# Result fetches that wait for the input's own slot count, and ten contexts added inside the expert loop

## The diff under test

Two things change. First, fetches 6, 7 and 8 wait for values that are read from a small table on the chip. DVE makes that table right behind the slot table (`final_waits`): for the levels 28, 30 and 32 tiles and each slot j from 67 to 78 it holds 16 x (j // 12), and 16 more if `ends` of that level is above j. SP reads 24 of these numbers into registers behind its first 12 loads, and waits for them ahead of the fetches. The constant table `kc` gets 24 more columns for this. The waits for all of slots 67 to 78 that were spread over the three fetches stand behind SP's last store.

Second, the additions are dealt out anew. Groups 0 to 4 (ten contexts) are added by DVE inside the loop, each as four additions of 128x256 (two halves, two results), in the steps that `ADD_AT` lists; SP stores them. Group 5 is added by TensorE, copied and stored by ACT. Groups 6, 7 and 8 stay with DVE behind the loop; ACT stores 6, SP stores 7 and 8.

```diff
-TAIL_PE = (0, 1)
-TAIL_DVE = (2, 3, 4, 5, 6, 7, 8)
-TAIL_OUT = (2, 3, 0, 1, 6)
-TAIL_SP = (4, 5, 7, 8)
+LOOP_ADDS = (0, 1, 2, 3, 4)
+TAIL_PE = 5
+TAIL_DVE = (6, 7, 8)
+ADD_AT = (58, 59, 61, 62, 64, 65, 67, 68, 70, 71, 73, 74, 76, 77, 79, 80, 81, 81, 82, 82)
+FINAL = {6: 3, 7: 4, 8: 5}
...
+            sp.wait_ge(s_fin, 1)
+            last = {}
+            for n, i in enumerate(FINAL):
+                last[i] = {}
+                for j in range(NS - UN, COVER[FINAL[i] - 1]):
+                    k = n * UN + j - (NS - UN)
+                    last[i][j] = sp.value_load(fin[0:1, k:k + 1], min_val=16 * (j // UN), max_val=16 * (j // UN + 1))
             scattered(1)
...
-            for j in range(NS - UN, COVER[2]):
-                sp.wait_ge(d_y[j % UN], 16 * (j // UN + 1))
+            def landed(i):
+                for j in range(NS - UN, COVER[FINAL[i] - 1]):
+                    sp.wait_ge(d_y[j % UN], last[i][j])
...
+            landed(6)
             fetch(6)
-            for j in range(COVER[2], COVER[3]):
-                sp.wait_ge(d_y[j % UN], 16 * (j // UN + 1))
+            landed(7)
             fetch(7)
-            for j in range(COVER[3], NS):
-                sp.wait_ge(d_y[j % UN], 16 * (j // UN + 1))
+            landed(8)
             fetch(8)
-            for i in TAIL_SP:
+            for i in LOOP_ADDS:
+                store_added(i)
+            for i in (7, 8):
...
+            for j in range(NS - UN, NS):
+                sp.wait_ge(d_y[j % UN], 16 * (j // UN + 1))
             sp.wait_ge(d_o, 16 * len(TAIL))
...
+            def final_waits():
+                reach = se[0:1, 1, :].rearrange("p (k e) -> p k e", e=NE)[:, LV - len(FINAL):LV, NE - 1:NE].to_broadcast([1, len(FINAL), UN])
...
+                ch.sync(dve.tensor_tensor(finf[:].rearrange("p (k j) -> p k j", j=UN), reach, at, ALU.is_gt))
+                dve.scalar_tensor_tensor(out=fin[:].rearrange("p (k j) -> p k j", j=UN),
+                                         in0=finf[:].rearrange("p (k j) -> p k j", j=UN), scalar=16.0, in1=base,
+                                         op0=ALU.mult, op1=ALU.add).then_inc(s_fin, 1)
...
+            def add_rows(n):
+                i, b, k = LOOP_ADDS[n // 4], n // 2 % 2, n % 2
+                c, w = TAIL[i]
+                o = X[:, (c + b) * CL:(c + b + 1) * CL, :]
+                rows = landing(c, w)[:, b * CL:(b + 1) * CL, k, :]
+                if k:
+                    dve.wait_ge(s_l1, n // 2 + 1)
+                else:
+                    dve.wait_ge(d_yl[i], 16)
+                dve.tensor_tensor(o, rows, o, ALU.add).then_inc(s_l2 if k else s_l1, 1)
...
+                run(j)
+                for n, at in enumerate(ADD_AT):
+                    if at == j:
+                        add_rows(n)
```

More of the change, by code:

```diff
@@ L94 @@
 K_HL = K_SB + 2 * NB
-KW = K_HL + NE
+K_FIN = K_HL + NE
+K_FINB = K_FIN + UN
+KW = K_FINB + UN
 WARM = 9
@@ L195, in build @@
         padr = sb("padr", [1, NE], I32)
+        fin = sb("fin", [1, len(FINAL) * UN], I32)
+        finf = sb("finf", [1, len(FINAL) * UN])
         sS = sb("sS", [P, 2, NB, GW])
@@ L243, in build @@
         r_f, r_fs = sem("r_f"), sem("r_fs")
+        s_fin, s_l1, s_l2 = sem("s_fin"), sem("s_l1"), sem("s_l2")
         p_gate = sem("p_gate")
@@ L347, in _, with store_added @@
                     fetch(FETCH[j])
-            for j in range(NS - UN, COVER[2]):
-                sp.wait_ge(d_y[j % UN], 16 * (j // UN + 1))
+            def landed(i):
+                for j in range(NS - UN, COVER[FINAL[i] - 1]):
+                    sp.wait_ge(d_y[j % UN], last[i][j])
+            def store_added(i):
+                c, w = TAIL[i]
+                sp.wait_ge(s_l2, 2 * LOOP_ADDS.index(i) + 2)
+                sp.dma_start(out_v[:, c:c + w, :],
+                             X[:, c * CL:(c + w) * CL, :].rearrange("p (c b) e -> p c (b e)", b=CL)).then_inc(d_o, 16)
+            landed(6)
             fetch(6)
-            for j in range(COVER[2], COVER[3]):
-                sp.wait_ge(d_y[j % UN], 16 * (j // UN + 1))
+            landed(7)
             fetch(7)
-            for j in range(COVER[3], NS):
-                sp.wait_ge(d_y[j % UN], 16 * (j // UN + 1))
+            landed(8)
             fetch(8)
-            for i in TAIL_SP:
+            for i in LOOP_ADDS:
+                store_added(i)
+            for i in (7, 8):
                 c, w = TAIL[i]
@@ L683, in _ @@
             slots()
+            final_waits()
             tally(2)
@@ L747, in dense_six @@
                 add_z(6)
-            steps(run, {0: dense_six, 1: lambda: add_z(7)})
+            def add_rows(n):
+                i, b, k = LOOP_ADDS[n // 4], n // 2 % 2, n % 2
+                c, w = TAIL[i]
+                o = X[:, (c + b) * CL:(c + b + 1) * CL, :]
[5 more added lines that the diff above has]
+                dve.tensor_tensor(o, rows, o, ALU.add).then_inc(s_l2 if k else s_l1, 1)
+            for j in range(-1, NS + 4):
+                if j == 0:
+                    dense_six()
+                if j == 1:
+                    add_z(7)
+                run(j)
+                for n, at in enumerate(ADD_AT):
+                    if at == j:
+                        add_rows(n)
             for n, i in enumerate(TAIL_DVE):
@@ L894, in _ @@
             steps(run)
[L895 to L905, removed]
+            c, w = TAIL[TAIL_PE]
+            act.wait_ge(r_f, 1)
+            act.activation(X[:, c * CL:(c + w) * CL, :].rearrange("p t e -> p (t e)"), PS[:, 0, :], ACT.Copy).then_inc(r_fs, 1)
+            act.wait_ge(r_fs, 1)
+            act.dma_start(out_v[:, c:c + w, :],
+                          X[:, c * CL:(c + w) * CL, :].rearrange("p (c b) e -> p c (b e)", b=CL)).then_inc(d_o, 16)
+            c, w = TAIL[TAIL_DVE[0]]
+            act.wait_ge(s_f2, 1)
+            act.dma_start(out_v[:, c:c + w, :],
+                          X[:, c * CL:(c + w) * CL, :].rearrange("p (c b) e -> p c (b e)", b=CL)).then_inc(d_o, 16)
         @block.tensor
@@ L1149, in _ @@
             pe.wait_ge(r_xl, NS)
[L1150 to L1156, removed]
+            c, w = TAIL[TAIL_PE]
+            pe.wait_ge(d_yl[TAIL_PE], 16)
+            at = PS[:, 0, :].rearrange("p (t e) -> p t e", e=P)
+            pe.matmul(at, ident, X[:, c * CL:(c + w) * CL, :], start=True, stop=False)
+            pe.matmul(at, ident, landing(c, w)[:, :, 0, :], start=False, stop=False)
+            pe.matmul(at, ident, landing(c, w)[:, :, 1, :], start=False, stop=True).then_inc(r_f, 1)
 def constants():
@@ L1178, in constants @@
     k[:, K_STEP + NE - 1:K_STEP + (LV - 1) * NE:NE] = 1 - NE
+    k[0, K_FIN:K_FIN + UN] = np.arange(NS - UN, NS)
+    k[0, K_FINB:K_FINB + UN] = np.arange(NS - UN, NS) // UN * 16
     kf = k[:, K_FOLD:K_FOLD + P]
```

2 lines of the change are left out of this document (added).

## The program it belongs to

```python
logits = xf @ gate_w + gate_b
scores = softmax(logits)
top_vals, top_idx = top_k(scores, 2)
cw = (one_hot(top_idx, 16) * top_vals[..., None]).sum(axis=1)
h = einsum('td,edh->teh', xf, w1) + b1
g = einsum('td,edh->teh', xf, w3) + b3
y = einsum('teh,ehd,te->td', silu(h) * g, w2, cw) + cw @ b2
z = silu(xf @ sw1 + sb1) * (xf @ sw3 + sb3) @ sw2 + sb2
out = x + attention + y + z
```

## The kernel as it stood

| what | value |
|---|---|
| time, median of 3 runs | 278.04 us (278.0 to 278.57) |
| span of the profiled execution, first to last instruction | 223.0 us |
| the rest of the median, around that span | 55.0 us |
| PE busy | 211.6 us (95%) |
| DVE busy | 176.6 us (79%) |
| POOL busy | 151.4 us (68%) |
| ACT busy | 118.3 us (53%) |
| TensorE's mean granted clock, of full speed | 0.982 |

### Its profile

One profiled execution on the slowest core, in us unless ns is written; L12 is line 12 of the kernel. 1 busy time (PEld: TensorE's weight loads), 2 busy tenths in 40 slices (PEclk: granted clock), 3 DMA queues, 4 the chain that ended last, 5 costly groups with the idle time before them and its releaser, 6 DMA issues.

```text
span 223.0 us, 4869 instructions
## 1 busy us (share of the span) xinstructions
PE 211.6 (95%) x1317; PEld 168.5 (76%) x1317; DVE 176.6 (79%) x493; ACT 118.3 (53%) x338; POOL 151.4 (68%) x171
## 2 busy tenths in 40 slices
PE   7989989999999999999799999999999999999980
PEld 6755569665478676446799999999999998999830
DVE  5999894988987988999467777777777776777694
ACT  2357896513313353343267666676766665676420
POOL 8216457777777777777647777777777777677730
PEclk9999996999999999999999999999999999999996
DMA  5999942111244754121103434434343469566578
GB/s 181 344 329 441 240 110 68 56 66 53 93 148 145 266 149 118 53 66 56 59 31 98 129 94 124 119 102 125 101 118 100 123 220 328 139 191 184 153 228 278
DMA packets 27579, 33.59 MB, mean 151 GB/s; under 512 B 4818, under 2 KB 23506, under 8 KB 27202
## 3 DMA queue, kind: packets, MB, share of 16 engines
q1 hardware_dynamic: 21620, 22.09, 34.5%
q0 software_dynamic: 4576, 9.91, 13.1%
q10 hardware_dynamic: 1360, 1.31, 1.8%
HBM read 18.95 MB, written 14.33 MB: 149 GB/s over the span
## 4 chain that ended last, share of the span: by engine, by line
PE 46%; issue 20%; DVE 14%; POOL 10%; DMA 5%; ACT 3%; SPq 0%; POOLq 0%
POOL ydram L431 10%; PE PS L994 9%; PE PS L961 6%; PE PS L962 6%; PE PS L1121 4%; PE PS L1142 4%; PE PS L971 3%; PE PS L949 3%; DVE XR L458 2%; DMA ydram<-fw 2%; PE PS L930 2%; DVE X L757 2%; DMA fw<-xslot 2%; DVE X L755 2%; PE PS L980 2%
## 5 line engine op out<-in xcount | busy, mean ns | idle before, releaser
L431 POOL DMA_INDIRECT ydram<-fw x79 | 75.7, 958 | 28.1 <-issue 24.8
L422 POOL DMA_INDIRECT xslot<-XR,idx x64 | 61.6, 963 | 23.6 <-issue 16.8
L1142 PE MATMUL PS<-fw 89*128 (+1 forms) x316 | 48.4, 275 | 0.1
L1142 PEld LDWEIGHTS PS<-fw 89*128 89x128 f32 (+1 forms) x316 | 41.3, 190 | 0.6 <-issue 0.5
L739 DVE TENSOR_TENSOR prod<-prod,PS 128x176 f32<-128x176 f32 x79 | 26.7, 338 | 18.7 <-ACT prod L887 18.3
L887 ACT ACTIVATE prod<-PS 128x176 f32<-128x176 f32 x79 | 25.1, 318 | 17.4 <-PE PS L1121 17.4
L883 ACT ACTIVATE rxh<-PS 128x128 fp32r<-128x128 f32 x79 | 21.9, 278 | 20.6 <-PE PS L1111 20.6
L1121 PE MATMUL PS<-w13h,rxh 128*128 x79 | 32.2, 407 | 0.2 <-DVE rxl L735 0.2
L891 ACT ACTIVATE fw<-PS 88x256 f32<-88x256 f32 x79 | 30.0, 380 | 0.6 <-PE PS L1131 0.6
L743 DVE TENSOR_SCALAR fw<-PS,fw 128x128 f32<-128x128 f32 x79 | 27.7, 351 | 1.4 <-PE PS L1142 1.4
L735 DVE TENSOR_TENSOR rxl<-PS,rxh 128x128 fp32r<-128x128 f32 x79 | 23.0, 291 | 6.0 <-ACT rxh L883 0.9
(11 more groups left out here) (146 smaller groups left out, 336.3 us busy)
## 6 DMA issues: line engine op xcount, KB each, us to landing
fw<-xslot SPq DMA_DIRECT2D x79, 72.0 KB, 1.9
fw<-in_w SPq DMA_DIRECT2D x1, 2816.0 KB, 16.3
X<-in_x SPq DMA_DIRECT2D x8, 256.0 KB, 6.3
XR<-ydram SPq DMA_DIRECT2D x4, 512.0 KB, 4.9
fw<-in_w SPq DMA_DIRECT2D x1, 1536.0 KB, 17.7
xnT<-ydram SPq DMA_DIRECT2D x3, 512.0 KB, 3.8
out<-X ACTq DMA_DIRECT2D x5, 256.0 KB, 2.4
ydram<-fw POOLq DMA_INDIRECT x79, 2.5
```

The costliest lines, as they stand in the source:

```text
L422: pool.indirect_dma_start(xslot, bass.IndirectOffsetOnAxis(ap=idx[:, k, t:t + 1], axis=0), XR[:, t, :], None).then_inc(d_sc[k][h][q], 16)
L431: pool.indirect_dma_start(ydram, bass.IndirectOffsetOnAxis(ap=RX[:, v, TOK:TOK + 1].bitcast(I32), axis=0), yb[:, v, :], None).then_inc(d_y ...
L1142: ins = pe.matmul(PS[:, 6 + b, 0:P], raT[0:n, b, k * P:(k + 1) * P], w2[0:n, bass.ds(e * 2 * P + k * P, P)], start=(k == 0), stop=(k == 1))
```

## Expected

DVE's additions, 8.3 us behind the loop, were taken as the bound, the last fetch close behind. -3.37 + 0.20 - 0.10 = -3.27 us gave span 219.7 and, with 55.0 us around it, 274.8 us; range 274.1 to 276.6.

## Measured

The kernel now needs 1.1% less time.

The changed kernel takes 276.81 us in the median of 20 runs, the kernel before 278.02 us in 20 runs beside it. The comparison leaves out runs that are lengthened by some us, 13 of the changed kernel's 20 among them, and gives a ratio of **0.9888 [0.9848, 0.9928]**, 3.1 us less (2.0 to 4.2), where the means of all 20 runs lie 1.5 us apart with an uncertainty of 1.4. The forecast of 274.8 us is a ratio of 0.9884. All three intervals hold 0.988, and the last one holds 1 as well.

A forecast was written before the change was run, and what follows sets the result against it.

The forecast's parts named there:

- Two limits, one behind the other: At the end: DVE's additions, 8.3 us behind the loop, and the last fetch, starting at 216.01; moving only one leaves the other.
- The additions: DVE behind the loop: 4.93 us of additions instead of 8.30, so 3.37 us less.
- The last store: At the span's end: four of nine stores leave earlier, so 0.10 us less, at most 0.4.
- The loop: Steps 58 to 77: fourteen additions there cost 0.20 us, between 0 and 0.4.
- 0.2%: Whole kernel: 0.56 us is about what a measurement can tell from no change.
- 55.0 us lie around the span, which I carry over unchanged: Outside the profiled span: timed median 278.04 less span 223.0 leaves 55.0 us, the same after the change.
- The loop's reserve: DVE in the loop: about 0.28 us free in each 1.26 us step to take in additions.
- one of the signs of being wrong: Steps 58 to 77: TensorE waiting for L735 or L739 would show the forecast wrong.
- Each addition waits behind POOL's scatter: Rival, steps 58 to 77: mean wait 0.36 us per addition, 0.9 us slower in all, 279.0 us; chance 0.07.
- The fetch doesn't come earlier: Rival, last fetch: table or register waits hold it to 216.01, gain only 0.35 us, 277.7 us; chance 0.07.
- The stores crowd: Rival, DMA at the end: 2.8 MB ends at 219.4, span 220.2, 2.8 us gained, 275.2 us or later; chance 0.09.
- The loop gives some back: Rival, loop: each of 14 additions costs TensorE 0.05 to 0.2 us, 0.7 to 2.8 us return, 275.3 to 277.4; chance 0.17.

The follow-up runs named there:

- All three intervals: Changed kernel against the kernel before, compared three times: 0.9888 [0.9848, 0.9928], 0.9816 [0.9731, 0.9900] and 0.9974 [0.9871, 1.0077].
- the second profile of before: The kernel before, profiled again with no edit: 279.72 us, span 277.9 us.
- the first of after: Profile of the changed kernel from its first comparison with the kernel before: time 279.08 us, span 277.3; ratio 0.9888.
- the third profile: The changed kernel unedited, run a third time beside the kernel with 53 useless additions: ratio to the kernel before 0.9974 [0.9871, 1.0077].
- the first page: The profile of the kernel before that the prediction was made from: span 223.0 us, median of timed runs 278.04 us.
- the second of after: The changed kernel unedited, run again beside the kernels with half the change each: ratio to the kernel before 0.9816 [0.9731, 0.9900].

## Looking back

### Why the prediction was right, and where it was not

**Two limits, one behind the other: shown.** With the fetch late DVE waits 2.69 us for it; with the additions left, DVE's 8.22 us stay; with both moved there is no such wait and 4.86 us stay. Neither half gains in the timed runs (1.0025 and 1.0102), both together do (0.9888). That the additions alone even cost time is no part of the two limits: it comes from five stores held up on SP.

**The additions: shown.** 8.30 to 4.93 was forecast, 8.23 to 4.86 came (the second profile of before against the first of after). Group 8 had landed long before; no wait for a fetch.

**The last store: mis-sized.** -0.10 us was taken, with 0.4 as the bound. From DVE's end to the span's were 3.0 us on both profiles of before, and 2.3, 2.4 and 3.1 in the three of after: about -0.6 us in the first two. The moving of the additions is not needed for this: with the early fetch alone it is 2.3 us too. It is 2.3 again with the late fetch and four of the five stores ahead of it; where the late fetch and all nine stores fall behind the loop it is 3.0 (before) and 5.1 (the additions alone). So the transfers that crowd there set it, as far as one profile of each tells. In the third profile group 5, which the prediction put off the path, came late through TensorE and ACT.

**The loop: not settled.** +0.20 us was taken, 0 to 0.4 the bounds. From the 54th to the last of the 79 recorded L743 (L779 now) the five profiles with the changed kernel's additions take 42.0 us (standard deviation 0.8), the three without any there 41.1 (1.3): 0.9 us, about its own uncertainty, and 0.1 us when one begins at the 55th. So the sum by traces is -3.4 - 0.6 (in two of three) + 0 to 1, against -3.1 measured and -3.27 forecast: the main term was right, and two small ones may have been off against each other. With 2.0 to 4.2 us as the bounds of what was measured, that the time was hit within 0.2 us is luck. The prediction took 0.2% for what can be told from no change, which was the spread of three runs; 20 runs of the same kernel lie between 275.0 and 281.0 us.

**"55.0 us lie around the span, which I carry over unchanged": this step failed.** 1.8 us lie around it. With as much around it the first page showed an execution of about 225 us; the 53 us more are in the dense part and in the loop, inside the span, and they are there in either kernel. Only for that reason did the carried number do no harm, and that is luck too. The loop's reserve was worked out from the wrong steps as well: 0.28 us of 1.26, where DVE in fact stands idle 0.9 us of each 1.8 us step. And one of the signs of being wrong says nothing here: TensorE does wait for L735 (19.4 us in the new profile of before, 26.8 for L771 in the second of after), in either kernel, because L735 stands behind a late L743.

**The rivals.** *Each addition waits behind POOL's scatter* falls: in the second profile of the changed kernel 15 additions from 220 to 265 us take 419 ns each, though POOL's scatters stand beside them. With all twenty behind the loop 8 of them stand beside a scatter and 12 do not; either kind takes 421 ns. One in the loop, in order of time, and the scatter beside it:

```profile
251.49 0.35 DVE L779 TENSOR_SCALAR fw<-PS,fw 128x128 f32<-128x128 f32 x1
251.75 0.41 DVE L795 TENSOR_TENSOR X<-XR,X 128x256 f32<-128x256 f32 x1
252.08 0.28 DVE L771 TENSOR_TENSOR rxl<-PS,rxh 128x128 fp32r<-128x128 f32 x1
...
251.58 0.95 POOL L456 DMA_INDIRECT ydram<-fw  x1 [1.93 <-DVE fw L779]
```

The next operation starts 0.33 us after the addition, before its 0.41 us are over. The Trainium skill, SBUF — State Buffer, section "Who interferes with whom", has a DVE instruction with two SBUF inputs contend with a GpSimd instruction that reads SBUF; no row here shows it, and none tells whether the issue of a scatter is such a read. The rule of the Trainium skill, VectorE: DVE Perf Modes, section "The DRAIN you can't avoid", that the next operation waits for the empty pipe, would make this 0.41 us; its remark on operations that are not held is what the rows bear out.

*The fetch doesn't come earlier* was priced at 277.7 us, 0.35 us less than before. The kernel with that fetch came out at 1.0102, 2.8 us more than before (1.3 to 4.3). The price left out what stands behind the fetch in SP's queue: five stores, the first of which could have left 31 us earlier (group 0's last addition ends at 237.7, the last fetch starts at 268.6). *The stores crowd* was the right mechanism, but it belonged to that case: with the early fetch two of the three profiles show nothing of it. *The loop gives some back* is not excluded at its lower end of 0.05 us an addition (0.7 us).

### What to carry to other kernels

Where two chains end within a few us of each other, price each half of a change alone as well: here the one alone gained nothing that could be told, and the other alone cost 2.8 us. Before a wait is left late on an in-order queue, list what is queued behind it, with its bytes. And where a profile's span lies far from the timed runs, take a second profile before any reserve is worked out from the first.

### What was not expected of the hardware

In every profile but the first page the loop stops about every third step: DVE waits 1.0 to 2.1 us, mostly 1.5 to 1.9, for the product of L1197 (L1142 before). In the second profile of the changed kernel:

```profile
208.54 0.61 PE L1197 MATMUL PS<-fw 89*128 x4
...
211.11 0.35 DVE L779 TENSOR_SCALAR fw<-PS,fw 128x128 f32<-128x128 f32 x1 [1.53 <-PE PS L1197]
...
208.00:213.00 5.00, 3.99 (x28) 3.24 (x28) 2.26 (x8) 2.23 (x9) 2.66 (x3) 1.00 0.31 91
```

The product's modelled end is 209.15 and its reader starts at 211.11, though the granted clock of the stretch is 1.00 (2.4 GHz) and the reader waits for nothing else; on the first page each of the 79 readers starts 0.04 us after that end. There are 16 to 24 such waits of over 1 us in a loop. The new profile of the kernel before has 20, which hold DVE for 29.5 us, most of the 33 us by which its loop is longer than on the first page. What makes them was not tried: they are there in both kernels, and no run here tells it. Nor was it tried where the dense part's 22 us come from; its granted clock is 0.92 there and 0.98 on the first page.
